# Reordering the opening of a cross-attention kernel: angles ahead of LayerNorm, keys of chunk 0 ahead of the queries, rotations by VectorE in groups

### Which function is being tuned?

```python
def rope_cos_sin(position_ids):
    inv_freq = 1.0 / ROPE_BASE ** (jnp.arange(0, HEAD_DIM, 2, dtype=jnp.float32) / HEAD_DIM)
    freqs = position_ids.astype(jnp.float32)[:, :, None] * inv_freq[None, None, :]
    emb = jnp.concatenate((freqs, freqs), axis=-1)
    return (jnp.cos(emb), jnp.sin(emb))
def apply_rope(x, cos, sin):
    return x * cos[:, None] + rotate_half(x) * sin[:, None]      # rotate_half: (-x2, x1)

q = _layernorm(x) @ W_q + b_q
k, v = jnp.split(y @ W_kv + b_kv, 2, axis=-1)                     # y: 8192 x 512
q, k = apply_rope(q, cos_q, sin_q), apply_rope(k, cos_k, sin_k)   # per head
attn = jax.nn.softmax(jnp.einsum('bhqd,bhkd->bhqk', q, k) / np.sqrt(32), axis=-1)
x = x + einsum('bhqk,bhkd->bhqd', attn, v) @ W_o + b_o
x = x + self_attention(_layernorm(x)); x = x + mixture_of_experts(_layernorm(x))
```

### What was edited?

The input of chunk 0 and the keys' weights are loaded first, then x, the queries' weights and the values' weights. VectorE takes the angles before LayerNorm, and the low parts of chunk 0 and of the keys' weights before it as well. The statistics of the four tiles of x are taken together, with one square root. TensorE projects three key groups of chunk 0, transposes x, projects the fourth and then the queries; the values follow. The queries' swapped halves come from a shuffle of VectorE instead of eight transfers, and the queries and the keys of chunk 0 are rotated by VectorE, group by group, between units 4 and 9. The table goes out in two halves with a semaphore each. The score bursts start at slot 120 instead of 72 and stand 11 slots apart until they are back on their old places (from the 48th on). The 22 matmuls on the identity at the start become 40.

```diff
@@ -230,33 +229,29 @@
-        wq, wk, wv, xn, qsw = y[0], vo[0], kr[1], ks, ks
+        wq, wk, wv, xn, qsw = ks, vo[0], kr[1], qe, kr[1]
...
 
-        t_wq = l_w.dma(SP, wq[:, :, :], A["wq"].rearrange("(k p) n -> p k n", p=128))
-        tp = None
+        def load_input(c):
+            return l_y.dma(SP, y[0][:, :, :], A["y"][c].rearrange("p (k n) -> p k n", k=4))
+
         for b in range(8):
         tp = l_b.dma(AC, posi[:, 1024:1536], A["pos_q"].to_broadcast([128, 512]))
+        t_y0 = load_input(0)
         t_wk = lane("l_wk").dma(SP, wk[:, :, :], wkv_[:, :, 0:512])
+        t_x = l_a.dma(SP, X[:, :, :], A["x"].rearrange("o (t p) d -> p (o t) d", p=128))
+        t_wq = l_w.dma(SP, wq[:, :, :], A["wq"].rearrange("(k p) n -> p k n", p=128))
         t_wv = l_wv.dma(SP, wv[:, :, :], wkv_[:, :, 512:1024])
 
-        AC.wait(t_wq)
-        m = AC.sig(nc.scalar.copy(wqh[:, :, :], wq[:, :, :]))
-        PL.wait(t_wq, m)
-        t_wqs = PL.sig(nc.gpsimd.tensor_tensor(wql[:, :, :], wq[:, :, :], wqh[:, :, :].bitcast(F32), ALU.subtract))
         PE.wait(t_const)
-        warm(22, 7)
-        t_n = [normalize(X, xn, t, t_x) for t in range(4)]
-        t_q = [transpose_tile(xn, xh, xl, t, t_n[t]) for t in range(4)]
-        t_wks = split(wk[:, :, :], Wh[:, :, 0:512], Wl[:, :, 0:512], t_wk)
-        t_wvs = split(wv[:, :, :], Wh[:, :, 512:1024], Wl[:, :, 512:1024], t_wv, None, PL)
-
-
+        warm(40, 7)
...
+        t_ang = DV.sig(nc.vector.tensor_scalar(ang[:, :], ang[:, :], 3.1415925, -3.1415925, ALU.min, ALU.max))
+
+        t_y0s = split(y[0][:, :, :], yh[0][:, :, :], yl[0][:, :, :], t_y0)
+        SP.wait(t_y0s)
+        t_y1 = load_input(1)
+        t_wks = split(wk[:, :, :], Wh[:, :, 0:512], Wl[:, :, 0:512], t_wk)
...
-            for hf in range(2):
+        AC.sig(nc.scalar.activation(cosv[:, :], cosv[:, :], ACT.Sin, scale=-1.0, bias=hpi[:, 0:1]))
+        AC.wait(t_sin)
+        t_cs = AC.sig(nc.scalar.mul(nn[:, 0:1024], sinv[:, 0:1024], -1.0))
+        SP.wait(t_cs)
+        for hf in range(2):
+            for s in range(2):
                 for t, src in ((0, cosv), (1, nn if s == 0 else sinv)):
-                    t_cscr = l_t.dma(SP, cscr[:, hf, s, :, t, :], src[:, hf * 512:(hf + 1) * 512])
+                    t_cscr = l_t[hf].dma(SP, cscr[:, hf, s, :, t, :], src[:, hf * 512:(hf + 1) * 512])
+        t_cscr = [(l.sem, l.n) for l in l_t]
+
+        DV.wait(t_x)
+        for t in range(4):
+            m = DV.sig(nc.vector.bn_stats(st6[:, t, :], X[:, t, :]))
+            DV.wait(m)
+            m = DV.sig(nc.vector.bn_aggr(mv[:, t, :], st6[:, t, :]))
+        AC.wait(m, t_eps)
+        t_dev = AC.sig(nc.scalar.activation(rstd[:, :], mv[:, :, 1], ACT.Sqrt, bias=epst[:, 0:1]))
+        t_wqs = split(wq[:, :, :], wqh[:, :, :], wql[:, :, :], t_wq)
+        DV.wait(t_dev)
+        m = DV.sig(nc.vector.reciprocal(rstd[:, :], rstd[:, :]))
+        DV.wait(m)
+        for t in range(4):
+            t_n = DV.sig(nc.vector.tensor_scalar(xn[:, t, :], X[:, t, :], mv[:, t, 0:1], rstd[:, t:t + 1],
+                                                 ALU.subtract, ALU.mult))
         cosq, sinq = cosv[:, 1024:1536], nn[:, 1024:1536]
-        DV.wait(ev, t_cs, t_sgn, t_sw)
-        for g in range(4):
-            a = DV.sig(nc.vector.tensor_tensor(qe[:, g, :], qe[:, g, :], cosq, ALU.mult))
-            b = DV.sig(nc.vector.tensor_tensor(qsw[:, g, :], qsw[:, g, :], sinq, ALU.mult))
-            DV.wait(a, b)
-            t_qrot = DV.sig(nc.vector.tensor_tensor(qe[:, g, :], qe[:, g, :], qsw[:, g, :], ALU.add))
-
-        def query_parts():
-
-            t_qs = split(qe[:, :, :], qh[:, :, :], ql[:, :, :], t_qrot)
-            return t_qs, write_parts(SP, l_q, (qh, ql))
+        ev, t_q = [], []
+
+        def query_input():
+
+            PE.wait(t_n)
+            for t in range(4):
+                for c in range(4):
+                    ins = nc.tensor.transpose(PS[:, t, c * 128:(c + 1) * 128], xn[:, t, c * 128:(c + 1) * 128], ident[:, :])
+                cols = slice(t * 128, (t + 1) * 128)
+                t_q.append(split(PS[:, t, :].rearrange("p (c n) -> p c n", c=4), xh[:, :, cols], xl[:, :, cols], PE.sig(ins)))
+
+        def project_queries():
+
+            PE.wait(t_q, t_wqs)
+            for g in range(4):
+                o = PS[:, (4, 5, 0, 1)[g], :]
+                ins = mm3(o, lambda k: wqh[:, k, g * 128:(g + 1) * 128], lambda k: wql[:, k, g * 128:(g + 1) * 128],
+                          lambda k: xh[:, k, :], lambda k: xl[:, k, :], 4)
+                m_ = PE.sig(ins)
+                AC.wait(m_)
+                ev.append(AC.sig(nc.scalar.activation(qe[:, g, :], o, ACT.Identity, bias=cst[:, 8 + g:9 + g])))
+                if g == 0:
+                    ev_sign.append(AC.sig(nc.scalar.activation(sinq, sinv[:, 1024:1536], ACT.Copy, scale=cst[:, 20:21])))
+            return m_
+
+        ev_sign, qrot, qhm = [], {}, {}
+
+        def rotate_query(g):
+
+            z, x_ = qsw[:, g, :], qe[:, g, :]
+            DV.wait(ev[g], ev_sign, t_wvs)
+            m_ = DV.sig(nc.vector.stream_shuffle(z, x_, halves))
+            DV.wait(m_)
+            a = DV.sig(nc.vector.tensor_tensor(x_, x_, cosq, ALU.mult))
+            b_ = DV.sig(nc.vector.tensor_tensor(z, z, sinq, ALU.mult))
+            DV.wait(a, b_)
+            qrot[g] = DV.sig(nc.vector.tensor_tensor(x_, x_, z, ALU.add))
+
+        def query_high(g):
+
+            AC.wait(qrot[g])
+            qhm[g] = AC.sig(nc.scalar.copy(qh[:, g, :], qe[:, g, :]))
+
+        def query_low():
+
+            DV.wait(qhm[3], qrot[3])
+            t_ql = DV.sig(nc.vector.tensor_tensor(ql[:, :, :], qe[:, :, :], qh[:, :, :].bitcast(F32), ALU.subtract))
+            SP.wait(qhm[3], t_ql)
+            qout.append(write_parts(SP, l_q, (qh, ql)))
+
+        qout = []
 
...
@@ -373,15 +398,16 @@
         def rope(c, g):
 
             x, z, ct = kr[c % 2][:, g, :], ks[:, g, :], cs[c % 2]
-            DV.wait(kev[c][g], t_qrot, ropes.get((c - 1, g)))
+            DV.wait(kev[c][g], t_wqs, ropes.get((c - 1, g)))
             m = DV.sig(nc.vector.stream_shuffle(z, x, halves))
-            PL.wait(m, csm[c])
-            a = PL.sig(nc.gpsimd.tensor_tensor(x, x, ct[:, 0, :], ALU.mult))
-            b_ = PL.sig(nc.gpsimd.tensor_tensor(z, z, ct[:, 1, :], ALU.mult))
-            PL.wait(a, b_)
-            ropes[c, g] = PL.sig(nc.gpsimd.tensor_tensor(x, x, z, ALU.add))
-            PL.wait(ropes[c, g], max_last.get(c - 2))
-            khd_m[c, g] = PL.sig(nc.gpsimd.tensor_tensor(khd[c % 2][:, g, 512:768], x[:, 0:256], x[:, 256:512], ALU.subtract))
+            E = PL if c else DV
+            E.wait(m, csm[c])
+            a = E.sig(E.e.tensor_tensor(x, x, ct[:, 0, :], ALU.mult))
+            b_ = E.sig(E.e.tensor_tensor(z, z, ct[:, 1, :], ALU.mult))
+            E.wait(a, b_)
+            ropes[c, g] = E.sig(E.e.tensor_tensor(x, x, z, ALU.add))
+            E.wait(ropes[c, g], max_last.get(c - 2))
+            khd_m[c, g] = E.sig(E.e.tensor_tensor(khd[c % 2][:, g, 512:768], x[:, 0:256], x[:, 256:512], ALU.subtract))
...
         def key_low(c):
-            PL.wait(khm[c, 3], kl_out.get(c - 1))
+            PL.wait(khm[c, 3], kl_out.get(c - 1), k_use[-1])
...
             r = [(cycle[0] + j) % 3 for j in range(3)]
-            PE.wait(t_qsplit, khm[c, g], khd_m[c, g], maxfree[r[0]], maxfree[r[1]])
+            PE.wait(qhm[g], khm[c, g], khd_m[c, g], maxfree[r[0]], maxfree[r[1]])
...
         yin[1], yhm[0], ylm[0] = t_y1, t_y0s, t_y0s
-        SP.wait(t_cscr)
         load_cs(0)
+        SP.wait(t_cscr[1])
         load_cs(1)
-        PE.wait(ev, t_wks, t_wvs)
-        AC.wait(t_wks, t_wvs)
+        PE.wait(t_wks)
+
         def at(u, m, fn, *a_):
             at_slot(12 * u + m, fn, *a_)
 
+        for g, u in enumerate((4, 5, 7, 9)):
+            at(u, 0, rope, 0, g)
+            at(u, 1, rotate_query, g)
+            at(u + 1, 4, key_high, 0, g)
+            at(u + 1, 8, query_high, g)
+        at(12, 0, query_low)
         for c in range(NCH):
             if c + 1 < NCH:
+                d = 0 if c else 4
                 for k, (u, m) in enumerate(((0, 9), (1, 4), (1, 9), (2, 4))):
-                    at(8 * c + u, m, y_high, c + 1, k)
-                at(8 * c + 2, 4, y_low, c + 1)
+                    at(8 * c + u + d, m, y_high, c + 1, k)
+                at(8 * c + 2 + d, 4, y_low, c + 1)
             for g in range(4):
-                at(8 * c + g + 1, 10, rope, c, g)
-                at(8 * c + g + 5, 4, key_high, c, g)
-            at(8 * c + 8, 5, key_low, c)
+                if c:
+                    at(8 * c + g + 1, 10, rope, c, g)
+                    at(8 * c + g + 5, 4, key_high, c, g)
+            at(8 * c + (8 if c else 11), 5, key_low, c)
             for i in range(8):
-                at(8 * c + 6 + i, 2, maxima_1, c, i)
-                at(8 * c + 6 + i, 7, maxima_2, c, i)
+                n = 8 * c + i
```

(71 more changed lines are left out.)

### What did one profiled run look like?

The page is one execution under the profiler, slowest core; times in us unless marked ns, Lnnn a source line. Parts: engine busy times, 40 slices in busy tenths (PEclk is TensorE's granted clock), DMA queues, the critical chain, the costliest instruction groups (busy, mean ns, idle before and its releaser), DMA issues.

```text
span 1717.3 us, 25439 instructions
## 1 busy us (share of the span) xinstructions
PE 1598.6 (93%) x9532; PEld 973.7 (57%) x9532; DVE 1179.8 (69%) x2759; ACT 1080.9 (63%) x1269; POOL 720.7 (42%) x385
## 2 busy tenths in 40 slices
PE   6599999999999779999999999999888879999998
PEld 4466666666666443434443444444655467888886
DVE  5567777777877759999988988998674452222222
ACT  3368777777777657878888888888422433333331
POOL 3197888888888649940000000000300114444442
PEclk8799999999999879999999999999977889999999
DMA  4454334334433384545545454553201005333441
GB/s 143 123 184 176 132 136 167 141 136 156 152 136 133 126 178 98 123 101 120 123 123 122 111 121 115 123 123 74 83 27 56 2 3 176 124 123 123 125 128 54
DMA packets 87339, 202.61 MB, mean 118 GB/s; under 512 B 8828, under 2 KB 9084, under 8 KB 84400
## 3 DMA queue, kind: packets, MB, share of 16 engines
q1 hardware_dynamic: 86816, 200.19, 39.8%
q10 hardware_dynamic: 400, 0.79, 0.2%
HBM read 144.22 MB, written 55.65 MB: 116 GB/s over the span
## 4 chain that ended last, share of the span: by engine, by line
PE 77%; DVE 9%; issue 6%; ACT 5%; DMA 1%; POOL 1%; SPq 1%; DVEq 0%; ACTq 0%; POOLq 0%
PE PS L114 41%; PE PS L637 12%; PE PS L669 11%; PE PS L411 7%; DVE acc L660 2%; ACT P L643 2%; PE PS L679 1%; PE PS L828 1%; DVE rc L940 1%; PE PS L825 1%; DMA y<-in_wq 1%; DVE rel L424 1%; PE PS L153 1%; DVE rec L614 1%; PE PS L910 1%
## 5 line engine op out<-in xcount | busy, mean ns | idle before, releaser
L643 ACT ACTIVATE P<-PS 128x1024 f32<-128x1024 f32 x512 | 481.9, 1037 | 99.0 <-PE PS L637 81.7
L660 DVE TENSOR_TENSOR acc<-acc,P 128x2048 f32<-128x2048 f32 x216 | 507.7, 2414 | 34.3 <-ACT P L643 34.2
L424 DVE CUSTOM_DVE_ANT_0 rel<-PS,rel 128x256 f32<-128x256 f32 x1024 | 363.2, 420 | 135.8 <-PE PS L411 131.4
L417 ACT ACTIVATE rel<-PS 128x1024 f32<-128x1024 f32 x256 | 263.3, 1029 | 113.1 <-PE PS L411 109.2
L669 PE MATMUL PS<-P,qe 128*32 128x512 f32 x2048 | 258.8, 604 | 0.7 <-ACT on L674 0.7
L108 POOL TENSOR_TENSOR w3l<-qk,w3h 128x2048 fp32r<-128x2048 f32 x2 | 9.1, 4562 | 482.7 <-ACT w3h L105 482.7
L108 POOL TENSOR_TENSOR El<-We,Eh 128x1536 fp32r<-128x1536 f32 x36 | 126.0, 3501 | 166.3 <-ACT Eh L105 166.2
L114 PE MATMUL PS<-Wh,R 128*128 128x512 f32 x512 | 188.3, 424 | 0.0
L114 PE MATMUL PS<-R,Eh 128*128 128x512 f32 x576 | 182.2, 397 | 3.0 <-POOL El L108 3.0
L114 PE MATMUL PS<-R,Wh 128*128 128x512 f32 x512 | 167.3, 408 | 10.0 <-ACT kr L510 9.0
L411 PE MATMUL PS<-khd,qh 32*128 32x256 f32 x2048 | 134.0, 336 | 29.6 <-POOL khd L384 10.7
(11 more groups left out here) (215 smaller groups left out, 2479.6 us busy)
## 6 DMA issues: line engine op xcount, KB each, us to landing
khd<-kscr SPq DMA_DIRECT2D x129, 256.0 KB, 4.0
We<-in_w_e SPq DMA_DIRECT2D x36, 768.0 KB, 5.8
y<-in_y SPq DMA_DIRECT2D x16, 1024.0 KB, 4.8
vscr<-cs SPq DMA_DIRECT2D x16, 1024.0 KB, 4.8
kscr<-khd SPq DMA_DIRECT2D x16, 1024.0 KB, 7.1
kscr<-kl SPq DMA_DIRECT2D x16, 1024.0 KB, 6.3
qe<-vscr SPq DMA_DIRECT2D x64, 256.0 KB, 4.7
kl<-kscr SPq DMA_DIRECT2D x63, 256.0 KB, 3.9
```

The source lines that it names most:

```text
L417: return AC.sig(nc.scalar.activation(rel[i][:, :, :, :], PS[:, 2 * b:2 * b + 2, :].rearrange("p j (t n) -> p j t n", t=2), ACT.Relu))
L424: m = DV.sig(nc.vector.tensor_tensor_reduce(out=rel[i][:, j, t, :], in0=PS[:, 2 * b + j, t * 256:(t + 1) * 256], in1=rel[i][:, j, t, :], s ...
L643: expm[s, pr] = spfree[b] = AC.sig(nc.scalar.activation(P[s % 4][:, 2 * pr:2 * pr + 2, :], PS[:, 2 * b:2 * b + 2, :], ACT.Exp, scale=SCALE))
L660: accm[s] = DV.sig(nc.vector.tensor_tensor(a[:, :, :], a[:, :, :], P[s % 4][:, :, :], ALU.add))
```

### What were the times without the change?

| | us |
|---|---|
| median of 3 runs | 1724.97 (1720.51 to 1726.48) |
| time of the profiled execution | 1718.63 |
| its span | 1717.3 |
| mean granted clock of TensorE | 0.955 |
| TensorE busy in the span | 1598.6 (93%) |
| VectorE, ScalarE, GpSimd busy | 1179.8, 1080.9, 720.7 |
| last transfer of positions | issued at 5.35, landed 8.0 later |
| first matmul of a key projection | 43.5 |
| first half of the first score burst | 82.1 |
| last matmul of the first pass | about 608 |

### What was predicted before the run?

TensorE's starved opening was taken as the bound, each idle microsecond removed before 150 us counting fully. 4 us earlier plus 9.3 less 0.7 made 12.6, less about 1 for packed scores: 1713 us, range 1704 to 1721.

### Faster or slower?

The edit hardly moved the run time (-0.35%).

The changed kernel takes 1716.51 us (median of 20 runs, 1713.27 to 1729.51), the kernel before 1724.12 us in the same comparison. The ratio is 0.9965, with a 95% interval of 0.9951 to 0.9978: 6.0 us faster, between 3.8 and 8.4. The ratio is not the quotient of the medians, which are 7.6 us apart; single runs scatter, and four of the 20 of the changed kernel took 1724 to 1730 us.

What follows compares the result with a forecast made beforehand.

Steps and rivals of the forecast that it cites:

- The chain through the opening: Before the steady stretch: angles 13 to 24 us, first key projection 29, queries done 57, VectorE's rotations to 86, scores 88.
- the end of this chain: End of the opening: ScalarE's evictions wait in order for VectorE's rotations, ending at 86 us, so first scores stall to about 88.
- The sum up to the first bursts: Opening to about 88 us: 4 us earlier, plus 3.4 units (9.3 us), less half a burst (0.7), is 12.6 us gained.
- the packed bursts: Scores every 11 slots instead of 12: TensorE may wait for VectorE's maxima, about 1 us taken off the gain.
- The prediction's own case for a slower kernel: Denser scores miss their bank by 0.3 us in some 48 bursts, rotations 8 us later: about 1734 us, chance 0.05.
- the late split of the values' weights: In the opening, behind the queries: the values' weights are split only then, a new wait of about 5 us.

### Why was the prediction right, and where its terms were off?

**The main cause.** The kernel is faster because TensorE loses less time before the first pass runs full, 58.6 us of idle or slow time instead of 62.2. (Lost time is the elapsed time less what the projection units and score bursts done by then take in the steady stretch, 2.708 and 1.348 us each, and less 10.8 us for the queries.) The first pass ends 3.6 us earlier, at 607.8 us instead of 611.4. The timed gain is 6.0 us (3.8 to 8.4), with the trace's value just under that interval; the rest of the program, unchanged, took 1106 to 1117 us in eight profiled executions, with a granted clock between 0.67 and 0.79 in the window from 1260 to 1400 us. That scatter hides a difference of 2 us.

That the angles' place matters was shown: with them behind LayerNorm the first pass ended at 612.7 us, 4.8 us later, and nothing was left of the gain. With the scores back on their old places 2.7 us of it went in the first pass. The two do not simply add up, since both act on one chain. By the whole time that last kernel was slower than the one before the change (1727.3 us, 1.0032 of its time, 1.0013 to 1.0050); the larger part of it lay behind the first pass, at a granted clock of 0.67, and why the clock was low there stays open. Not tried by themselves were the 40 matmuls on the identity instead of 22, the shuffles in place of transfers, the order of the loads and the statistics taken together, so how much of the 3.6 us each of them holds is not shown.

**The chain through the opening was forecast, and holds but for one stretch.** The prediction had the angles from 13 to 24 us, the first key projection at 29, the queries done at 57, units 4 to 9 from 62 to 78, VectorE's rotations to 86, the scores going on at 88. Measured were 14.4 to 24.9, 29.3, 55.2, 60.1 to about 86, 88.9 and 90.7. The stretch is that of units 4 to 9: TensorE stood from 73.3 to 78.2 us, behind a ScalarE copy that waited in turn for a late rotation. The prediction's best step is the end of this chain. ScalarE takes its instructions in order, and one of its evictions waits for the last query rotation, since it writes into the tensor that holds the swapped halves of the queries. The first ReLU of the scores stands behind that eviction, though its scores were there at 86.6 us:

```profile
86.06 0.51 PE L437 MATMUL PS<-khd,qh 32*128 32x256 f32 x8
89.04 0.69 ACT L554 ACTIVATE kr<-PS,cst 128x512 f32<-128x512 f32 x1 [3.33 <-DVE qe L340]
89.62 1.02 ACT L443 ACTIVATE rel<-PS 128x1024 f32<-128x1024 f32 x1
```

**The sum up to the first bursts.** Forecast were 12.6 us. By the lost time at unit 10 it was 10.9 (61.9 less 51.0). The scores went on at 90.7 us, 2.7 later than forecast. One product of a query rotation took 4.35 us too long, 5.04 us instead of 0.69, and the rotations ended at 88.95 us where the forecast had 86:

```profile
70.65 4.91 POOL L394 TENSOR_TENSOR R<-y,R 128x2048 fp32r<-128x2048 f32 x1 [70.21 <-PE PS L114]
```

```profile
71.08 5.04 DVE L338 TENSOR_TENSOR kr<-kr,nn 128x512 f32<-128x512 f32 x1
```

It began 0.4 us behind GpSimd's low part of chunk 1 and ended 0.56 us behind its end. The Trainium skill, page "SBUF — State Buffer", section "SBUF: two separate sides", says that a VectorE operation with two inputs in SBUF and a GpSimd operation that reads SBUF take one pair of ports by an exclusive lock: whichever starts first has it for its whole instruction, and the other is blocked. The trace agrees: 5.04 us against 0.69 us.

**The step that was missing: the low part of the queries in front of the maxima.** The prediction let the steady stretch begin with the first burst. It did not: between units 10 and 16 TensorE lost another 4.8 us. Of these, 3.8 us come in one step at unit 13. VectorE takes the low part of all queries, 2.42 us from 99.94 us on, ahead of the maxima of a burst; TensorE waits 1.83 us for them. Before the change this operation ran at 68.3 us, ahead of the first burst. The granted clock then fell, though TensorE was busy again:

```profile
100.00:105.00 5.00, 3.17 (x25) 2.19 (x26) 5.00 (x17) 2.26 (x3) 4.78 (x4) 1.00 0.90 252
105.00:110.00 5.00, 5.00 (x27) 3.24 (x26) 3.62 (x20) 2.25 (x4) 5.00 (x2) 0.66 0.45 170
110.00:115.00 5.00, 5.00 (x40) 3.19 (x38) 2.85 (x16) 4.17 (x6) 4.78 (x6) 1.00 0.81 311
```

At 0.66 over 5 us an estimated 1.7 us are lost, nearly as much as in the pause itself. The other 1.0 us comes by unit 12, where the granted clock was 0.61 from 92 to 96 us, behind the pause of 2.76 us at the first burst.

That it is this operation, and not a backlog of VectorE from 29 us of rotations, the other runs show. The low part took between 2.42 and 3.38 us in the changed kernel and the five others that take it in one operation behind unit 10 (2.42, 2.43, 2.63, 3.04, 3.22 and 3.38), and each had a pause of TensorE right behind it, of 1.83, 1.87, 2.30, 2.47, 2.62 and 2.41 us. With the values' weights early the rotations ended already at 75.0 us, and the step at units 12 to 13 was 4.5 us all the same. And VectorE was not full: ahead of the second burst's maxima it sat idle for 1.80 us. Taken in four pieces between later bursts, the low part left no step at unit 13, but its first piece took 3.08 us beside a GpSimd operation of 4.63 us and made a pause of 1.86 us there. So the loss from unit 10 to 16 fell only from 4.8 to 3.5 us. What a place away from both the maxima and GpSimd would give was not tried.

**The term that was mis-sized: the packed bursts.** The prediction took about 1 us off for bursts 11 slots apart instead of 12. It was 2.8 us (lost time 55.8 at unit 16, 58.6 at unit 56). With 10 slots, in a single execution, the burst's period stayed at 3.9 us while TensorE's work in it fell to 3.61, every second half burst waited 0.22 to 0.27 us for the maxima, and behind unit 16 the loss was 4.6 us over some 16 packed bursts. So the period is set by the way from the scores over ScalarE's ReLU and VectorE's maxima to the free bank. Twelve slots, 4.056 us, are above it; eleven, 3.83 us, are 0.06 to 0.07 below; that times the 40 packed bursts that are left at unit 16 is 2.4 to 2.8 us. The prediction's own case for a slower kernel named this very mechanism, but at 0.3 us a burst, which holds for 10 slots and not for 11.

So 10.9 less 4.8 (the low part and the low clock) less 2.8 (the packed bursts), with 0.3 us that the kernel before loses after unit 10, is 3.6 us at the end of the first pass, where 11.6 had been forecast. The range of 1704 to 1721 us held the time, 1716.5 us, and the direction was right, but about two thirds of the first pass's forecast gain went in the two steps behind the opening. The size of the forecast is not confirmed by the trace: it was 11.6 us, the timed gain is 6.0. That the time lay in the range owes something to the range's width of 17 us.

**A wait that was seen but under-priced.** The prediction called the late split of the values' weights a wait of about 5 us. As a pause of TensorE it was 4.96 us. Its price was 12.6 us: with this one split put ahead of the query projection the kernel took 1705.2 us (0.9904 of the kernel before, 0.9890 to 0.9919), and the first pass ended at 595.3 us. VectorE had been idle 14.2 us in front of it, though the first queries were there at 47.7 us and, in the kernel with the split early, the table at 47.9, and all rotations stood behind it in VectorE's order. With the split early they began at 47.9 us instead of 60.75, 12.8 us earlier.

**That VectorE rotates the keys of chunk 0** is not where the gain comes from: with GpSimd doing it the first pass ended 1.7 us earlier, and the kernel took 0.9983 of the time before (0.9959 to 1.0006), so against before no difference can be told. The two engines then got in each other's way, 1.24 to 1.76 us for VectorE's products of 0.69.

### What carries over to other kernels?

Price a wait by all that stands behind it in the order of each engine, and not by the pause of the bottleneck engine alone: the values' weights stopped TensorE for 5 us and cost 12.6 us, because the rotations stood behind them on VectorE. When an operation is moved, look at what comes to stand behind it: the low part of the queries held up no burst where it stood before, and 1.8 us of pause with as much again of low clock in front of the maxima. When work is postponed and then caught up, check the period of its own chain against the new spacing: one that is 0.07 us too tight costs little each time, but it does so for the whole catch-up. And take a local quantity, such as the lost time of the bottleneck engine by units done, when the run's scatter elsewhere is as large as the effect.

### What did the runs show of the hardware?

I had not expected that moving the keys' half of each pair of rotations to GpSimd leaves the period of a pair as it was: 6.0 us with VectorE alone (pairs beginning at 60.0 and 66.0 us) and 5.9 us with both engines (59.7 and 65.7 us), VectorE's products growing from 0.69 to between 1.24 and 1.76 us and GpSimd's from 1.28 to as much as 1.73. The same section of the Trainium skill's page "SBUF — State Buffer" has the two engines wait for each other and not share; the trace agrees: the recorded times overlap, but the ends alternate (61.8, 62.4, 63.5, 64.1, 65.2 and 65.7 us, GpSimd first).

In the kernel before the conversion of the positions took 5.36 us beside a GpSimd operation; in the changed one, with GpSimd idle, the same conversion took 0.96 us. The early angles are thus shorter as well as earlier: 10.5 us in all, against 19.1 us (32.1 to 51.2) before.

A quarter of the queries' low part (128x512) took 3.08, 1.37, 1.48 and 0.96 us in its four pieces, 6.9 us in all, where the whole in one operation took 2.42 us. The 3.08 us ended 0.55 us behind a GpSimd operation, as the 5.04 us did (0.56).
